# Attention and expert layer: the pieces of neighbouring batches all stand behind odd steps

## The diff under test

The slot tables are changed, and nothing else. Every piece that TensorE had behind an even step now stands behind an odd one, mostly the one before it; so the scores of an even step and of the odd one after it follow each other directly. The stack transposes go to 25, 27, 29 and 31, the down products, which stood together behind 28, two by two to 27 and 29, and the first evacuation of ScalarE from 17 to 18. Several pieces now share a step, and within a step the order of the code holds: projection, output transposes, transposes of phase C, logits, FFN step, ranks (`c_count`), down products, then the pieces of phase A.

```diff
-        A_TRANSPOSE_SLOT = 2
-        PROJECT_SLOTS = (4, 6, 8, 10)
+        A_TRANSPOSE_SLOT = 1
+        PROJECT_SLOTS = (3, 5, 7, 9)
         KEYS_SLOTS = (19, 21)
-        STACK_SLOTS = (26, 27, 28, 30)
-        EVACUATE_SLOTS = (17, 34)
-        OUT_SLOTS = (20, 36)
-        C_TRANSPOSE_O_SLOT, C_PROJECT_SLOT, C_TRANSPOSE_H_SLOT, C_COPY_H_SLOT = 6, 8, 15, 15
-        LOGIT_SLOTS = (17, 17, 19, 20)
+        STACK_SLOTS = (25, 27, 29, 31)
+        EVACUATE_SLOTS = (18, 34)
+        OUT_SLOTS = (21, 35)
+        C_TRANSPOSE_O_SLOT, C_PROJECT_SLOT, C_TRANSPOSE_H_SLOT, C_COPY_H_SLOT = 5, 7, 15, 15
+        LOGIT_SLOTS = (17, 17, 19, 19)
         COUNT_SLOT, SIGMOID_SLOT = 21, 23
-        FFN_SLOTS = (17, 20, 22, 24)
-        DOWN_SLOTS = (28, 28, 28, 28)
+        FFN_SLOTS = (17, 19, 21, 23)
+        DOWN_SLOTS = (27, 27, 29, 29)
```

## The computation

```python
h = _layernorm(x) * (1 + ca) + sa
q, k, v = rms_norm(proj(Wq), qn_w), rms_norm(proj(Wk), kn_w), proj(Wv)
attn = softmax(einsum('bhnd,bhmd->bhnm', q, k) * scale)
x = x + ga * (einsum('bhnm,bhmd->bhnd', attn, v) merged @ Wo.T)
h = _layernorm(x) * (1 + cb) + sb
shared = (silu(h @ shared_gate) * (h @ shared_up)) @ shared_down
logits = h @ gate_w; expert = argmax(logits); score = sigmoid(max(logits))
routed = swiglu of h * score with the weights of its expert
x = x + gb * (shared + routed)
```

## Baseline

| what | value |
|---|---|
| median of three runs | 898.42 us (898.36 to 898.82) |
| the profiled execution | 901.14 us, its span 899.0 us |
| TensorE busy | 831.0 us, 92% |
| ScalarE busy | 667.6 us, 74% |
| VectorE busy | 634.8 us, 71% |
| exponentials (512) | 508.6 us; 102.5 us idle before them, 102.3 of it for score products |
| value products (2048) | 273.6 us |
| score products (1024) | 182.1 us; 12.3 us idle before them |

### Its profile

The page is one execution under the profiler, slowest core; times in us unless marked ns, Lnnn a source line. Parts: engine busy times, 40 slices in busy tenths (PEclk is TensorE's granted clock), DMA queues, the critical chain, the costliest instruction groups (busy, mean ns, idle before and its releaser), DMA issues.

```text
span 899.0 us, 18457 instructions
## 1 busy us (share of the span) xinstructions
PE 831.0 (92%) x5655; PEld 382.5 (43%) x5656; DVE 634.8 (71%) x2241; ACT 667.6 (74%) x1092; POOL 223.0 (25%) x297
## 2 busy tenths in 40 slices
PE   3499999999999999999999999999999879999994
PEld 1223334343434343444443434434343355666662
DVE  8655969686868777786869696969673474666663
ACT  1398988888888888897979797888889604666652
POOL 2000131212212130303121212121212222655553
PEclk9599999999999999999999999999999989999997
DMA  2993020202011020202010202020101255555551
GB/s 64 309 325 97 1 67 2 66 2 65 22 45 46 22 66 2 67 1 66 2 67 1 66 1 67 1 66 2 48 10 40 95 157 146 157 148 150 151 142 39
DMA packets 47680, 65.03 MB, mean 72 GB/s; under 512 B 5230, under 2 KB 39175, under 8 KB 47568
## 3 DMA queue, kind: packets, MB, share of 16 engines
q1 hardware_dynamic: 40736, 46.32, 18.3%
q0 software_dynamic: 6656, 16.93, 5.1%
q10 hardware_dynamic: 176, 0.40, 0.1%
HBM read 40.11 MB, written 24.56 MB: 72 GB/s over the span
## 4 chain that ended last, share of the span: by engine, by line
PE 73%; DVE 13%; issue 5%; ACT 4%; DMA 3%; SPq 1%; POOL 0%; DVEq 0%; POOLq 0%; ACTq 0%
PE pv L1291 22%; PE sc L1280 13%; PE sc L1476 6%; PE ps_a L1225 5%; DVE stack L787 4%; PE ps_c L1369 3%; PE ps_a L1241 3%; PE ps_a L1360 3%; ACT arena L565 2%; PE ps_a L1361 2%; PE ps_c L1325 2%; DMA stack<-expert_rows 2%; PE ps_c L1313 2%; PE pv L1299 1%; DVE ffn_t L917 1%
## 5 line engine op out<-in xcount | busy, mean ns | idle before, releaser
L565 ACT ACTIVATE arena<-sc 128x1024 f32<-128x1024 f32 x512 | 508.6, 1029 | 102.5 <-PE sc L1280 102.3
L1291 PE MATMUL pv<-arena,vx 128*32 128x512 f32 x2048 | 273.6, 606 | 0.8 <-ACT arena L565 0.8
L1280 PE MATMUL sc<-arena 32*128 32x512 f16 x1024 | 182.1, 386 | 12.3 <-ACT arena L565 10.8
L1280 PEld LDWEIGHTS sc<-arena 32*128 32x128 f16 x1024 | 45.5, 91 | 222.5 <-issue 115.3
L536 POOL DMA_INDIRECT out<-o_tok,m_id x80 | 78.5, 981 | 70.0 <-issue 40.7
L1476 PE MATMUL sc<-wgu,qk_sq 128*128 x160 | 83.0, 601 | 0.4 <-DVE qk L1145 0.4
L508 POOL DMA_INDIRECT expert_rows<-rows,place_i x64 | 64.1, 1002 | 76.0 <-DVE rows L929 51.3
L1139 DVE SCALAR_TENSOR_TENSOR qk<-qk,sc 128x256 f32<-128x256 f32 x80 | 33.7, 421 | 49.9 <-ACT qk L647 49.8
L647 ACT ACTIVATE qk<-sc 128x256 f32<-128x256 f32 x80 | 30.6, 383 | 49.5 <-PE sc L1476 49.5
L1291 PEld LDWEIGHTS pv<-arena,vx 128*32 128x32 f32 x2048 | 40.3, 108 | 59.8 <-issue 37.8
L737 DVE TENSOR_TENSOR qk<-ps_a,wn_all 128x256 f32<-128x256 f32 x61 | 25.5, 418 | 52.6 <-ACT qk_sq L570 52.6
(11 more groups left out here) (241 smaller groups left out, 1364.6 us busy)
## 6 DMA issues: line engine op xcount, KB each, us to landing
stack<-expert_rows SPq DMA_DIRECT2D x51, 194.0 KB
expert_rows<-tmp_c SPq DMA_DIRECT2D x2, 3104.0 KB, 20.0
mod_c<-mod_rows SPq DMA_DIRECT2D x16, 256.0 KB, 3.6
wgu<-in_L_ffn_routed_gate_w SPq DMA_DIRECT2D x1, 4096.0 KB, 22.5
wgu<-in_L_ffn_routed_up_w SPq DMA_DIRECT2D x1, 4096.0 KB, 33.2
z<-in_L_attn_x SPq DMA_DIRECT2D x14, 256.0 KB, 3.4
hT<-expert_rows SPq DMA_DIRECT2D x10, 194.0 KB
h_a<-expert_rows SPq DMA_DIRECT2D x10, 194.0 KB
```

What stands on the lines that cost most here:

```text
L565: nc.scalar.activation(probs[s % NP], sc[s % 2][:, :], ACT.Exp, scale=c_reg).then_inc(exp_done, 1)
L1280: last = te.matmul(sc[s % 2][:, n * N:(n + 1) * N], qks[p][q, 1, g, t * 128:(t + 1) * 128], qks[p][q, 0, g, :], start=True, stop=True)
L1291: last = te.matmul(pv[g // 2][32 * j:32 * j + 32, :], vx[p][:, t, g * HG + j, :], probs[(2 * u + j // 2) % NP][:, j % 2 * N:(j % 2 + 1) * ...
```

## Forecast, written ahead of the run

TensorE, ScalarE and VectorE were taken as closely balanced, VectorE setting the pace in the middle; 1.1 us a batch over some 14 batches gives 15 us, less about 3 at the ends: 898.4 + 12 = 910 us, range 892 to 920.

## Timing with the edit

Change in run time: +0.97%.

The changed kernel takes 909.05 us (906.68 to 910.78, five runs) against 898.82 us of the kernel before on the same chip: a ratio of 1.0097, with a 95% interval of 1.0076 to 1.0117. The profiled execution has a span of 906.9 us, 7.9 more than that of the profiled execution before. That one took 901.14 us, more than its kernel's median, so the traces show somewhat less than the 10.2 us by which the medians differ.

What follows compares the result with a forecast made beforehand.

Steps and rivals of the forecast that it cites:

- the delay of the rank products: Middle stretch: ranks issued after the third FFN step, so places begin near 404.6, not 402.90, 1.7 us later, VectorE idle.
- The price of that delay: Middle stretch: of the 1.7 us by which the places slip, a little comes back; 1.5 us a batch counted as cost.
- The wait at the end of a batch: Last stack transpose from step 30 to 31: its 0.69 us copy no longer hidden, next scores wait about 0.7 us more.
- The gain between steps 2 and 8: Paired score products between steps 2 and 8: about 1.1 us of real gain a batch, limited by ScalarE's exponentials.
- The first and the last batch: Ends of the batch loop: with fewer pieces, these two batches should give back about 3 us.
- the sum of a batch: Batch with both neighbours: 1.5 + 0.7 - 1.1 = 1.1 us slower, over some 14 batches 15 us.
- the 3.4 that the prediction saw for TensorE: Even steps losing their piece: about 0.3 us TensorE time each, eleven of sixteen, at most 3.4 us of a 42.8 us batch.

## Review

### Why the prediction was right in its direction, and which terms missed

The forecast was 910 us, slower, within 892 to 920; measured were 909.05 us. The main cause of the slowdown was named, but the terms of the sum were off, and the total is near only because their errors cancel.

**The main cause is the delay of the rank products,** the short products on TensorE from which VectorE finds each token's place within its expert. The change left them behind step 21 and put the third FFN step behind 21 too, ahead of them. That step waits for VectorE's second activation, so the ranks end about 1.5 us later, and VectorE sits idle for 1.43 us before the places in every batch. With only the order of these two swapped, and every pairing kept, the kernel took 891.94 us and not 909.05. With only the ranks moved behind the FFN step in the kernel before, it took 914.28 us and not 900.47.

**The price of that delay was too high.** The prediction let the places begin 1.7 us later, said that a little would come back, and counted 1.5 us a batch. The idle time is 1.43 us, but a batch pays 0.99 us for it in the changed kernel (43.18 us, and 42.19 with the order swapped) and 0.95 us in the kernel before (43.76 for 42.81). About 0.5 us comes back behind the places: from there to the first stack transpose it takes 5.05 us with late ranks and 5.56 with early ones in the changed kernel, 5.55 and 6.06 in the kernel before.

**A gain beside it was missed.** The prediction took the rest of VectorE's chain as fixed. But in the kernel before, one of the eight subtractions that make the low parts of the stack took 1130 ns in each batch, where their median is 284, while GpSimd made its rows. In the changed kernel GpSimd makes them later, and the eight went from 2.54 to 1.70 us. The kernel before with ScalarE's sigmoid, which starts GpSimd's rows, moved alone took 893.47 us for 900.47, 0.45 us a batch. It isn't the late ranks that brought this gain: with the ranks alone late the long subtraction stayed (up to 934 ns), and with the ranks early again in the changed kernel it stayed away (292 ns at most). The traces point to the fourth FFN step, which moved from 24 to 23: ScalarE now has its activation ahead of the sigmoid and waits 0.91 us for its products first. No run moves that step alone.

The Trainium skill states the rule, in "SBUF — State Buffer", section "Who interferes with whom": a VectorE instruction with two SBUF inputs contends with a GpSimd instruction that reads SBUF. Here the trace agrees: both inputs of the subtraction lie in SBUF, GpSimd reads h_c and the scores in its 1.09 us, and the subtraction lost 0.85 us.

**The wait at the end of a batch was right.** The last stack transpose moved from step 30 to 31, and the next batch's first scores were to wait 0.7 us for its copy; they wait 0.79, in a stretch 0.69 us longer. With the old slots of stack transposes and down products in the changed kernel, that stretch lost 0.64 us, a batch 0.31, and the kernel took 901.89 us. The other 0.33 us went to the first stack transpose, which then stands a step later.

**The gain between steps 2 and 8 was over-sized, but real.** It was put at 1.1 us. From a batch's first scores to VectorE's residual, with which the second norm of the batch before begins, it is 0.74 us, 11.97 to 11.23. The same 11.22 us stand there without the wait at the end of the batch, so it isn't that wait made good. The paired scores ran together, four in 0.39 us, but the two exponentials behind them take 1.94 us, and in these steps ScalarE has an evacuation of 0.58 us and three squares of about 0.38 us besides. Part of the gain may come from the projection ahead of the residual, which now stands behind step 7 and not 8; no run separates this from the pairs. Over the whole kernel TensorE is busy 32.2 us less, and mostly waited instead.

**The first and the last batch gave nothing back.** They were to return about 3 us. Up to 77 us the two traces are level; thirteen batches of 0.37 us are 4.8 of the 7.9 us. Of the rest, 2.4 us lie between the end of these batches and the output projection of the last one, which has the same late ranks, and 1.6 in the tail up to the down products, where TensorE's clock was lower (below); behind that 0.8 us come back. This end is uncertain: the stage of the experts, which no kernel here changes, took from 153.7 to 156.7 us in the six traces.

So the sum of a batch, 1.5 + 0.7 - 1.1 = 1.1 us, was three times the measured 0.37, and the end, forecast at minus 3, came out at plus 3 in the traces. That 910 lies so near to 909.05 is luck.

As for the pairing itself: with the ranks first, a batch took 42.19 us; the kernel before without GpSimd's collision took 42.36 without the new pairs. Neither has the idle time before the places or the long subtraction, so the whole set of moved slots is worth about 0.17 us a batch of the 3.4 that the prediction saw for TensorE: some 0.75 us gained at the start of a batch and 0.69 lost to the wait at its end. That wait is still in the 42.19; the two repairs together were not tried.

### What to carry to other kernels

When pieces are regrouped to save an engine's time, write down the order in which they now stand within a slot: a short piece that another engine is waiting for should not stand behind a long one that waits for that engine. A TensorE that shows 92% busy isn't by that the one that sets the pace; look for the stretch where another engine runs without a gap, and count every microsecond added to its chain. And look at the longest of a group of equal instructions, not at the mean alone: one that takes four times the median may be a collision, and moving the other party can be worth more than the change under study: here it took the kernel before from 900.47 to 893.47 us.

### What was unexpected of the hardware

The collision above is the largest: one VectorE subtraction of 128x128 grew from 284 to 1130 ns while GpSimd ran, and GpSimd's two small instructions beside the subtractions took 0.34 us each where they took 0.19 undisturbed. In the kernel before, all 14 long subtractions end 146 to 150 ns after GpSimd's row instruction of 1.09 us, and began 103 to 105 ns after it started. In the kernel before with late ranks they begin 251 to 395 ns after it started and again end 143 to 147 ns behind its end, so they take only 794 to 934 ns. In these traces the subtraction doesn't run more slowly by a factor; it ends only when GpSimd is through.

Four score products, each on another 32 rows of the array, took 0.39 us together when issued without a wait, as two did. The Trainium skill, in "TensorE: Matmul & The Clock Gate", section "Part 3: Packing small matmuls — row/col tiling", says that matmuls on different 32-row tiles run concurrently; the trace agrees.

TensorE's clock in the tail behind the last batch fell at another moment. The windows view of both kernels (stretch, length, busy time of PE, PEld, DVE, ACT and POOL, then granted clock, DMA share and GB/s), of the kernel before and of the changed one:

```profile
717.50:723.50 6.00, 5.95 (x19) 3.77 (x20) 3.96 (x15) 0.00 (x0) 1.58 (x3) 0.72 1.04 350
726.50:729.50 3.00, 3.00 (x18) 2.74 (x18) 1.87 (x15) 0.86 (x3) 0.56 (x3) 1.00 0.98 271
```

```profile
724.70:730.70 6.00, 5.63 (x22) 3.43 (x22) 4.10 (x16) 0.00 (x0) 1.37 (x3) 1.00 1.04 361
733.70:736.70 3.00, 3.00 (x12) 2.64 (x12) 1.41 (x12) 0.00 (x0) 0.00 (x0) 0.50 1.05 289
```

Before, the fall came in the products that only keep the clock up (L1343, 6.36 us), and the FFN products behind them had the full 2.4 GHz. In the changed kernel those fillers had the full clock (4.68 us), and the FFN products ran at half, 1.2 GHz. TensorE had been waiting in turns of 0.7 to 1.0 us for other engines ahead of both. From the output projection to the down products the tail took 19.22 us for 17.65; the FFN products took 0.63 us each at half and 0.38 at the full clock. The kernels with the ranks first, with the ranks late and with the old slots at the end of a batch show 0.50 there as well, the one with the later sigmoid 1.00. These are single executions; whether the moment goes with the kernel or changes from run to run, and what sets it, stays open, since no run was made for it.
